# Swin block on one core: order of the setup work, fewer first transfers, and an earlier place for the bias products

**Trace summary.** The page is one execution under the profiler, slowest core; times in us unless marked ns, Lnnn a source line. Parts: engine busy times, 40 slices in busy tenths (PEclk is TensorE's granted clock), DMA queues, the critical chain, the costliest instruction groups (busy, mean ns, idle before and its releaser), DMA issues.

```text
span 3069.9 us, 140288 instructions
## 1 busy us (share of the span) xinstructions
PE 2907.6 (95%) x56368; PEld 2017.7 (66%) x56368; DVE 2495.1 (81%) x6310; ACT 2510.4 (82%) x5244; POOL 1959.7 (64%) x3532
## 2 busy tenths in 40 slices
PE   3799999999999999999999999999999999999997
PEld 2566666666666666666666666666666666666664
DVE  4788888888888888878888888888888888888884
ACT  1688888888888888978888888888888888878885
POOL 2466666666666666656766666666666666666664
PEclk9899999999999999999999999999999999999999
DMA  2001101101101101101101101101011011011000
GB/s 64 11 18 34 35 21 32 34 21 32 34 18 34 35 19 34 35 18 34 33 20 34 30 23 35 30 22 34 23 30 35 25 29 35 27 26 34 19 18 25
DMA packets 69352, 88.55 MB, mean 29 GB/s; under 512 B 12144, under 2 KB 68272, under 8 KB 68720
## 3 DMA queue, kind: packets, MB, share of 16 engines
q1 hardware_dynamic: 65968, 78.92, 9.0%
q10 hardware_dynamic: 2752, 0.67, 0.1%
HBM read 41.01 MB, written 38.54 MB: 26 GB/s over the span
## 4 chain that ended last, share of the span: by engine, by line
PE 57%; ACT 27%; issue 11%; DVE 2%; POOL 1%; ACTq 1%; DMA 0%; POOLq 0%; DVEq 0%
PE ps L362 25%; PE ps L579 7%; ACT x_tok L737 6%; PE ps L511 5%; PE ps L534 5%; PE ps L591 4%; ACT gelu L820 4%; ACT xn_tok L737 4%; PE ps L383 4%; PE ps L426 4%; PE ps L480 2%; ACT h_hi L820 2%; ACT L827 2%; ACT expd L827 2%; ACT L820 1%
## 5 line engine op out<-in xcount | busy, mean ns | idle before, releaser
L820 ACT ACTIVATE gelu<-ps,bias 128x392 f32<-128x392 f32 x768 | 471.9, 614 | 138.0 <-PE ps L362 130.0
L1353 POOL TENSOR_TENSOR logits<-logits,row_max 128x392 f32<-128x392 f32 x384 | 339.8, 885 | 375.2 <-DVE row_max L1104 375.2
L820 ACT ACTIVATE h_hi<-ps,bias 128x392 f16<-128x392 f32 x768 | 471.1, 613 | 0.0
L1347 POOL TENSOR_TENSOR h_lo<-gelu,h_hi 128x392 f16<-128x392 f32 x384 | 354.2, 928 | 146.5 <-ACT h_hi L820 145.8
L1002 DVE BATCH_NORM_STATS2 stats<-ps 98x6 f32<-98x192 f32 x1024 | 308.5, 353 | 103.0 <-PE ps L412 102.3
L1361 POOL TENSOR_TENSOR probs<-expd,row_inv 128x392 f32<-128x392 f32 x384 | 339.5, 891 | 25.7 <-DVE row_inv L1114 19.4
L1276 POOL TENSOR_TENSOR var<-mv,eps_sb 98x4 f32<-98x4 f32 x256 | 66.1, 258 | 416.3 <-DVE mv L1010 416.3
L1128 DVE TENSOR_TENSOR h_lo<-gelu,h_hi 128x392 f16<-128x392 f32 x384 | 327.4, 853 | 4.0 <-ACT h_hi L820 4.0
L1097 DVE SCALAR_TENSOR_TENSOR logits<-ps,score_bias 128x392 f32<-128x392 f32 x384 | 215.2, 560 | 110.9 <-PE ps L480 103.2
L1030 DVE TENSOR_TENSOR pt_lo_sb<-ps,pt_hi_sb 128x294 f16<-128x294 f32 x512 | 220.9, 449 | 85.7 <-ACT pt_hi_sb L751 84.2
L1280 POOL TENSOR_TENSOR rstd<-var,power_sb 98x4 f32<-98x4 f32 x256 | 259.0, 1012 | 20.1
(11 more groups left out here) (168 smaller groups left out, 10200.2 us busy)
## 6 DMA issues: line engine op xcount, KB each, us to landing
xa<-in_x SPq DMA_DIRECT2D x112, 196.0 KB
out_dram<-out_a SPq DMA_DIRECT2D x112, 196.0 KB
xb<-in_x SPq DMA_DIRECT2D x112, 98.0 KB
out_dram<-out_b SPq DMA_DIRECT2D x112, 98.0 KB
xa<-in_x SPq DMA_DIRECT2D x16, 112.0 KB
out_dram<-out_a SPq DMA_DIRECT2D x16, 112.0 KB
xa<-in_x SPq DMA_DIRECT2D x16, 84.0 KB
out_dram<-out_a SPq DMA_DIRECT2D x16, 84.0 KB
```

Of the source, the lines that this page charges most:

```text
L820: act.activation(tile, bank("f", i)[:, 0:T], ACT.Gelu, bias=bias[:, BF1 + j:BF1 + j + 1], scale=1.0 / W_SCALE).then_inc(done, 1)
L1347: pool.tensor_tensor(h_lo[par][:, j, :], gelu[:, j, :], h_hi[par][:, j, :], ALU.subtract).then_inc(low_pool, 1)
L1353: pool.tensor_tensor(rows, rows, row_max[:, n, :].unsqueeze(2) .to_broadcast([128, NW, N]), ALU.subtract).then_inc(s_shifted, 1)
```

**Starting point.**

- median of 3 runs: 3075.05 us (3074.45 to 3078.71)
- profiled execution, its own time: 3071.71 us
- span of that profile: 3069.9 us
- TensorE busy: 2907.6 us (95%)
- VectorE busy: 2495.1 us (81%)
- ScalarE busy: 2510.4 us (82%)
- GpSimd busy: 1959.7 us (64%)
- mean granted TensorE clock: 0.989
- first transfers on ScalarE's queue after the identity: 23

**Task.**

```python
x = jnp.transpose(x, (0, 2, 3, 1)); shortcut = x
xs = jnp.roll(_ln(x, norm1_g, norm1_b), (-SHIFT, -SHIFT), axis=(1, 2))
xw = xs.reshape(B, H//WS, WS, W//WS, WS, C).transpose(0, 1, 3, 2, 4, 5).reshape(-1, N, C)
q, k, v = split(xw @ qkv_w.T + qkv_b)
attn = softmax(q @ k.T * HD**-0.5 + rpb + mask)
x = shortcut + unroll((attn @ v) @ proj_w.T + proj_b)
h = gelu(_ln(x, norm2_g, norm2_b) @ fc1_w.T + fc1_b, approximate=False)
return jnp.transpose(x + (h @ fc2_w.T + fc2_b), (0, 3, 1, 2))
```

**Modification.** The gist is in three parts. The weights of q, k and v are fetched with four transfers for each of the two stages in place of seven; the columns that stand twice in w_v are copied on VectorE (`values_twice`), the bias of the hidden layer counts among the late loads, and the doubled bias columns come with two transfers in place of four. VectorE takes the statistics of groups 0 and 1 and the mean and variance of them ahead of `qkv_weights()`. TensorE runs the bias products ahead of the transposes "xt" 2, in a bank that no "xt" uses, where they stood ahead of "nt" 0.

```diff
@@ -45,7 +45,7 @@
 PH = HEADS // 2
 HT = HID // 128
 QKV_SCALE, W_SCALE = 16.0, 64.0
-EARLY_LOADS, LATE_LOADS = 16 * 23, 16 * 11
+EARLY_LOADS, LATE_LOADS = 16 * 14, 16 * 12
 PAIR_MOVES, EDGE_MOVES = 16 * 4, 16 * 8
 WIDE = 512
 FULL, LAST = W - WS, W - (WS - SHIFT)
@@ -140,7 +140,7 @@
         bias_full = sem("bias_full")
         qkv_ready, bias_ready = sem("qkv_ready"), sem("bias_ready")
         fc1_ready, fc2_ready, fc1_bias_ready = sem("fc1_ready"), sem("fc2_ready"), sem("fc1_bias_ready")
-        pool_setup = sem("pool_setup")
+        values_twice, pool_setup = sem("values_twice"), sem("pool_setup")
         dve_chain = sem("dve_chain")
         table_loaded = [sem("exp_loaded"), sem("gelu_loaded")]
         consts_ready, psum_clear = sem("consts_ready"), sem("psum_clear")
@@ -224,6 +224,9 @@
         LAG = {(kind, i): lag for kind, i, _, lag in ORDER}
 
 
+        BIAS_BANK = min(set(range(8)) - {BANK["xt", g] for g in range(NPAIR)})
+
+
 
         def emptied(kind, i):
             if kind == "xt":
@@ -398,6 +401,9 @@
             pe.wait_ge(psum_clear, 1)
 
             def to_tokens(name, s, g, a, b, full, done):
+                if name == "xt" and g == 2 and s == 0:
+                    pe.wait_ge(values_twice, 1)
+                    biases(ps[:, BIAS_BANK, :], OQ, BF1, beta1_sb)
                 if name == "yt" and g == 0 and s == 0:
                     wait_bank(name, g, s)
                     pe.wait_ge(late_in, LATE_LOADS)
@@ -414,9 +420,6 @@
             def to_channels(name, s, i, tok, done, full):
 
                 if name == "nt" and i == 0 and s == 0:
-                    wait_bank(name, i, s)
-                    pe.wait_ge(early_in, EARLY_LOADS)
-                    biases(bank(name, i), OQ, BF1, beta1_sb)
                     pe.wait_ge(bias_ready, 1)
                 pe.wait_ge(done, 8 * s + 8)
                 wait_bank(name, i, s, known=(done,))
@@ -713,20 +716,23 @@
             act.dma_start(ident_sb[:, :], ident).then_inc(ident_in, 16)
             for stage, c0, c1 in ((stage_a, 0, CA), (stage_b[0:CB, :], CA, C)):
 
-                for col, src in ((OQ, w_qk[c0:c1, 0:2 * CA]), (OQ45, w_qk[c0:c1, 256:320]),
-                                 (OQ45 + CB, w_qk[c0:c1, 256:320]), (OK45, w_qk[c0:c1, 320:384]),
-                                 (OK45 + CB, w_qk[c0:c1, 320:384]), (OV, w_v[c0:c1, :]),
-                                 (OV + C, w_v[c0:c1, CA:C])):
-                    act.dma_start(stage[:, col:col + src.shape[1]], src).then_inc(early_in, 16)
+                rows = c1 - c0
+                act.dma_start(stage[:, OQ:OQ45], w_qk[c0:c1, 0:2 * CA]).then_inc(early_in, 16)
+                for half in range(2):
+                    act.dma_start(stage[:, OQ45:OV].rearrange("p (a b c) -> p a b c", a=2, b=2)
+                                  [:, :, half, :],
+                                  w_qk[c0:c1, 2 * CA:2 * CA + 2 * CB].rearrange(
+                                      "p (a c) -> p a c", a=2)).then_inc(early_in, 16)
+                act.dma_start(stage[:, OV:OV + C], w_v[c0:c1, :]).then_inc(early_in, 16)
             for dst, src in ((g1_sb, g1), (beta1_sb, beta1)):
                 act.dma_start(dst[:, :], src).then_inc(early_in, 16)
             act.dma_start(bias_in[:, BQ:BK + 1], b_qk[:, 0:2]).then_inc(early_in, 16)
             for half in range(2):
                 rows = slice(CB * half, CB * half + CB)
-                act.dma_start(bias_45[rows, 0, :], b_qk[0:CB, :]).then_inc(early_in, 16)
-                act.dma_start(bias_45[rows, 1, :], b_qk[CB:128, :]).then_inc(early_in, 16)
+                act.dma_start(bias_45[rows, 0:2, :], b_qk.rearrange("(a p) c -> p a c", a=2)
+                              ).then_inc(early_in, 16)
             act.dma_start(bias_in[:, BVA:BVB + 1], b_v).then_inc(early_in, 16)
-            act.dma_start(bias_in[:, BF1:BF1 + HT], b_fc1).then_inc(early_in, 16)
+            act.dma_start(bias_in[:, BF1:BF1 + HT], b_fc1).then_inc(late_in, 16)
             act.wait_ge(consts_ready, 1)
 
             def normed(s, g, tok, name, shift, rstd, ready, full, done):
@@ -962,6 +968,10 @@
             def qkv_weights():
                 dve.wait_ge(early_in, EARLY_LOADS)
                 dve.tensor_copy(bias_in[:, BQ45:BK45 + 1], bias_45[:, :, 2])
+                for stage in (stage_a, stage_b[0:CB, :]):
+                    last = dve.tensor_copy(stage[:, OV + C:OF1], stage[:, OV + CA:OV + C])
+                last.then_inc(values_twice, 1)
+                dve.wait_ge(values_twice, 1)
                 link(dve.tensor_copy(stage_b[CB:128, 0:OF1], stage_b[0:CB, 0:OF1]))
                 split(stage_a, wa_hi, wa_lo, OQ, OF1, g1_sb[:, 0:1], QKV_SCALE, 0)
                 split(stage_b, wb_hi, wb_lo, OQ, OF1, g1_sb[:, 1:2], QKV_SCALE, OF1
@@ -969,7 +979,7 @@
 
             def qkv_biases():
                 dve.wait_ge(bias_full, 1)
-                biased_by(bank("nt", 0), 0, BF1, QKV_SCALE).then_inc(bias_ready, 1)
+                biased_by(ps[:, BIAS_BANK, :], 0, BF1, QKV_SCALE).then_inc(bias_ready, 1)
 
             def fc1_biases():
                 dve.wait_ge(bias_full, 2)
@@ -994,8 +1004,6 @@
                     last = split(stage, hi_t, lo_t, OPJ, NWT, None, W_SCALE, at + HID)
                 last.then_inc(fc1_ready, 1)
 
-            qkv_weights()
-
             def statistics(name, full, t, stats, g, chain):
                 dve.wait_ge(full, 4 * t + g + 1)
                 for par in range(2):
@@ -1020,6 +1028,8 @@
 
             def mean_variance_1(t, h):
                 mean_variance(t, h, stats1, mv1, stat1_chain, aggr1)
+                if t == 0 and h == 0:
+                    qkv_weights()
 
             def mean_variance_2(u, h):
                 mean_variance(u, h, stats2, mv2, stat2_chain, aggr2)
```

**Forecast.** TensorE bounds the kernel after about 45 us, behind a serial setup chain. Landing 5 us earlier and 13.2 us in place of 24.2 start the transposes 16 us earlier; less 1 us for the clock: 3060 us, range 3054 to 3067.

**After the run.** The kernel needs nearly the same time, 0.41% less.

The changed kernel took 3063.49 us (median of 5 runs, 3055.20 to 3074.68), the kernel before 3075.05 us (median of 5 runs, the three of the table above and two more, 3071.77 to 3082.29). The ratio of the changed kernel to the one before is 0.9959, with a 95% interval of 0.9939 to 0.9979: 12.6 us faster, by the interval between 6.5 and 18.8 us.

What follows compares the result with a forecast made beforehand.

Steps and rivals of the forecast that it cites:

- When the first transfers land: First transfers of the setup: last one that counts issued near 9 us, landed near 15.2, 5 us earlier.
- The first two groups leave the path: Setup: groups 0 and 1 normalised while the transfers are on the way, off the path; the 5 us split hidden.
- From the landing to the transposes: Setup: 0.6 us copies, 6.3 bias products, 6.3 to normalised tokens, 13.2 in place of 24.2; transposes start near 28.5.
- The clock: TensorE idles some 5 us before the first transposes back; next matmuls may run longer at half clock: 1 us off.
- way to end slower: TensorE's ramp, 80 to 110 us: worse clock costs 12 us, two such stretches give 3084 us; slower, chance 0.02.

**Why the prediction was right in direction and range, and what it mis-sized.**

The prediction was 3060 us, 15 us under before; measured were 3063.49 and a ratio that stands for 12.6 us. That the median lies so near is in part luck: the five runs of the changed kernel go from 3055.20 to 3074.68 us, and two of them lie above the predicted range of 3054 to 3067. The main cause of the gain: the setup is one serial chain up to the first transposes of the normalised tokens, the change took 15.8 us out of it (these transposes start at 28.87 us in place of 44.66 in the traces), and each engine does the rest in the same order. How much of that reaches the end differs from one execution to the next: the profiled one of the changed kernel had lost it all, while the ratio over all runs keeps 12.6 us.

- **When the first transfers land.** The prediction let the last one be issued near 9 us and land near 15.2. It was issued at 8.70 and had landed at 15.90, 7.2 us later and not 6.2, so the landing missed by 0.7 us. Fourteen and 23 transfers both go out while the 16 DMA engines are full: from 2 to 18 us their busy share was 0.89 to 1.11 before and 0.91 to 1.19 after. What made this wait 1 us longer was not tested. With the 23 transfers put back the start of the transposes moved by 4.0 us, and the kernel stayed 11.1 us faster than before.
- **The first two groups leave the path.** The statistics of the first two of four groups of x now come ahead of the split of the weights, and the prediction had these groups normalised while the transfers are on the way. They were done at 17.5 us, 1.6 us behind the landing, but 5 us before TensorE needed their banks, so they are off the path all the same. With the split of the weights put first again the transposes started 4.4 us later; that kernel was 7.1 us faster than before in place of 12.6, a difference within the noise.
- **From the landing to the transposes.** Predicted were 0.6 us of copies, 6.3 of bias products and 6.3 from the third transposes of x to the normalised tokens, 13.2 in place of 24.2. Measured were 0.4 (15.90 to 16.31), 6.2 (to 22.47) and 6.4 (to 28.87): 13.0. With the landing at 15.2 the prediction's terms give 28.4, put there as near 28.5.
- **The clock.** The prediction took 1 us off the 16 for matmuls that run longer at half clock, and let the rest reach the end nearly whole. That holds as far as the first table of attention biases, which VectorE adds up at 40.41 us in place of 55.16: 14.8 of 15.8 us are left. But the loss does not end there. The changed kernel's lead over the one before was 14.4 us at the first products of the hidden layer (115.40 in place of 129.83) and 12.0 at the first store. This is the term that was mis-sized: in this trace it is 3.8 us by then, not 1. The prediction's way to end slower, a worse clock while the work ramps up, did occur, but at some 2 us and not at 24. In the stretch that it named the clock was 0.78 in both kernels (80 to 110 us before, 65.6 to 95.6 after).

The last of these needs the granted clock (PEclk), in stretches of 10 us just before and just behind the start of the hidden layer. The first pair of rows is the kernel before, where it starts at 129.83; the second pair is the changed kernel, where it starts at 115.40. The columns are those of busy time by stretch: bounds, us, PE, PEld, DVE, ACT, POOL, PEclk, DMA share, GB/s.

```profile
120.00:130.00 10.00, 4.72 (x129) 3.68 (x128) 8.52 (x29) 8.42 (x20) 6.88 (x14) 0.84 0.01 2
130.00:140.00 10.00, 10.00 (x217) 7.11 (x216) 6.78 (x16) 9.40 (x22) 5.55 (x7) 0.78 0.02 3
```

```profile
105.40:115.40 10.00, 5.49 (x125) 4.28 (x124) 8.18 (x28) 8.21 (x19) 6.78 (x13) 0.67 0.00 1
115.40:125.40 10.00, 9.49 (x130) 6.25 (x130) 6.35 (x14) 7.37 (x17) 4.17 (x5) 0.56 0.01 3
```

The changed kernel runs the same work at 0.67 and 0.56 where the one before had 0.84 and 0.78. In these columns 0.5 is 1.2 GHz and 1 is 2.4 GHz, so behind the start of the hidden layer the clock was at its lower level for 8.8 of 10 us in place of 4.4. As TensorE is busy there nearly all the time, 4.4 us more at half clock cost about 2.2 us (an estimate), and the lead fell by 2.4.

Behind the first store the lead goes on falling in this trace, but there less by the clock than by waits of TensorE for which the profile has no cause (they are listed under "issue"). The rows are two of the kernel before, from 200 to 3060 us, and the same two of the changed kernel: line, us in total, times, longest. L362 and L365 are the float16 products of the weights, L511 and L514 the transposes of the attention probabilities.

```profile
PE ps L362 <- issue: 7.4, 7, 2.1
PE ps L511 <- issue: 3.4, 4, 1.3
```

```profile
PE ps L365 <- issue: 11.0, 9, 2.1
PE ps L514 <- issue: 8.2, 7, 1.9
```

All such waits together come to 33.3 us before and to 43.8 in the changed kernel's trace, 10.5 more. At half clock TensorE ran some 21 us before and some 25 after (summed over stretches of 4 us from 200 to 3040), which costs about 2 us more (an estimate). The lead fell by 15.0 us from the first store to the last, and these two make up some 12.5 of it; the rest is open. The other traces go the same way: the one with the bias products wholly as before had 46.8 us of such waits and lost 17.9 us of lead, the one with 23 transfers again had 33.6 and lost none; the remaining four lie between in both. One step shows both at once. The changed kernel's step that ends at 732 us holds such a wait of 2.1 us and a stretch at 0.96; it took 48.5 us, and the one before's took 45.7.

```profile
686.00:732.00 46.00, 42.87 (x786) 29.74 (x784) 36.87 (x94) 36.18 (x75) 28.17 (x52) 0.96 0.09 24
732.00:778.00 46.00, 45.34 (x886) 31.48 (x884) 37.84 (x97) 39.12 (x82) 29.00 (x54) 1.00 0.10 29
```

Such stretches lie at other places in each trace. With the bias products last again, in their spare bank, the trace had a lead of 16.6 us at the first store and still 14.7 near 400 us; the changed kernel's had 12.0, 7.9 near 410 us, and at the last store it was 3.0 us behind. The spread of one kernel's times goes with this: the changed kernel's two slowest runs (3074.68 and 3072.89 us) had mean clocks of 0.988 and 0.987, its fastest (3055.20) 0.992. What starts the waits without a cause, no run tested. Nor do the runs settle whether the changed kernel meets them more often than the one before, or whether its profiled run was an unlucky one: its five mean clocks were 0.987 to 0.992, and 30 runs of the kernel before had the same bounds.

On TensorE's clock the Trainium skill says in "TensorE: Matmul & The Clock Gate", section "What's actually happening", that the throttled level is the default and that activity releases it. The trace agrees: with TensorE kept busy by transposes of the identity, whose results nobody uses, one bias product took 0.38 us in place of 0.59. The clock fell near 19 us, and the products took 0.59 again; ahead of that TensorE had stood idle for 2.2 us and then run bias products of one column for 2.3, and the run does not tell which of the two let it fall.

What each part is worth depends on the others. By the start of the transposes back to channels (44.66 us before, 28.87 after):

| kernel | start, us | ratio to before |
|---|---|---|
| changed kernel | 28.87 | 0.9959 (0.9939 to 0.9979) |
| statistics first alone | 38.13 | 0.9972 (0.9954 to 0.9991) |
| changed, weights' split first again | 33.24 | 0.9977 (0.9963 to 0.9992) |
| changed, 23 transfers again | 32.88 | 0.9964 (0.9948 to 0.9979) |
| changed, bias products wholly as before | 33.87 | 0.9964 (0.9945 to 0.9982) |
| changed, bias products last, in the spare bank | 26.39 | 0.9949 (0.9935 to 0.9963) |
| changed, TensorE kept busy | 27.57 | 0.9936 (0.9919 to 0.9953) |

All intervals exclude 1, so each of these kernels is faster than the one before. All overlap the changed kernel's, so what one part is worth is told by the starts alone. Undoing one part costs 4.4, 4.0 or 5.0 us at that start, 13.4 together. The third part is told by its place, ahead of the third transposes of x, but the place is not what brings its 5.0 us: it is the PSUM bank. Before, the bias products were written to the bank of the transposes that follow, which is also that of the fourth group of x, and so could not start until that group was normalised. With the products late and the bank of before the transposes started at 33.87 us; late and in the spare bank, at 26.39; early, in the spare bank, at 28.87. The prediction did not see this, but did not need it, as it took the products out of the chain's end by reading the new order.

**What to carry to other kernels.**

In a setup, write down the chain from the last landing to the first real work, and move out whatever does not need that landing: here 11 of 15.8 us came from work that had merely stood behind it. Before moving a small product to another place in the order, look at the bank it writes; a spare bank may give more than the place. A lead won at the start reaches the end only as far as the clock and the engine's later waits let it: of the 12.0 us at the first store the changed kernel's trace kept none, and of the 16.6 with the bias products last and in the spare bank it kept 10.0. So for a gain of half a per cent compare landmarks of two traces, and many runs, and not two spans.

**What the runs showed of the hardware that was not expected.**

The granted clock of the profile reads 1.00 for the first 38 us of the changed kernel, but matmuls of 392 columns start 0.325 us apart until 38.6 us and 0.17 apart at full clock (the kernel before, from 52.95 on). So for the start of these traces the column cannot be relied on; the spacing of equal matmuls can. The rows are the changed kernel's.

```profile
33.10 0.53 PE L365 MATMUL ps<-xna_lo,wa_hi 128*128 128x392 f16 x1
33.42 0.53 PE L365 MATMUL ps<-xna_hi,wa_lo 128*128 128x392 f16 x1
33.75 0.53 PE L365 MATMUL ps<-xn,wb_hi 128*128 128x392 f16 x1
...
38.62 0.42 PE L365 MATMUL ps<-xn,wb_hi 128*128 128x392 f16 x1
38.87 0.33 PE L365 MATMUL ps<-xn,wb_lo 128*128 128x392 f16 x1
```

The float32 bias products of q, k and v run at half clock too: in the changed kernel they start 0.51 us apart, and 0.31 apart where TensorE had been kept busy and the clock was up. The twelve with one column each take 6.2 us, of which TensorE's weight loads are busy 6.0.
